# Three blocks closed without GpSimd's drain, and the last two iterations of the first hop in another order

### Which function is being tuned?

```python
edge_index = jnp.stack([src, dst])
h = jnp.maximum(_layernorm(x), 0.0)
x = x + edge_attention(h, edge_attr_16, W_msg, b_msg, W_attn, b_attn, src, dst)
#   w_m, w_a = per edge 16x16 matrices from edge_attr_16; e1 = w_m*h[src]; e2 = w_a*h[src]
#   softmax of e2 over the edges of one dst; sum of e1*softmax per dst
h = jnp.maximum(_layernorm(x), 0.0)
x = x + sage(relu(sage(h)))
#   sage(h) = (mean over edges of h[src] per dst) @ W_l + b + h @ W_r
```

### What does the change do?

Three blocks (the two of `setup` and that of `edge_softmax`) are opened with `no_gpsimd_drain=True`. The blocks of `first_hop` and `hop_and_nodes` stay as they were. In `first_hop`, TensorE turns the last iteration (`forth(48)`) ahead of `back(47)`; VectorE runs `scan(47)` and `scan(48)` with no `means` in between, and `means(47)` and `means(48)` behind both. NI is 49.

```diff
--- before.py
+++ after.py
@@ -167,7 +167,7 @@
             sem(n) for n in ("v_keep", "v_end", "v_off", "v_offn", "v_prod", "v_row", "v_srcf", "v_mask", "v_sel", "turned", "v_out"))
         stored, stacked, v_last = sem("setup_stored"), sem("stacked"), sem("v_last")
 
-        with nc.Block() as block:
+        with nc.Block(no_gpsimd_drain=True) as block:
             @block.sync
             def _(sp):
                 sp.wait_ge(filled, 1)
@@ -890,9 +890,11 @@
 
                 pe.wait_ge(cleared, 4)
                 for i in range(NI + 1):
+                    if i == NI - 1:
+                        forth(i)
                     if i >= 1:
                         back(i - 1)
-                    if i < NI:
+                    if i < NI - 1:
                         forth(i)
                     if i == NT + 1:
                         pe.wait_ge(counted, NT)
@@ -981,6 +983,9 @@
                         split_b2()
                     if i >= 1:
                         scan(i - 1)
+                    if i == NI:
+                        means(i - 2)
+                    if i >= 1 and i != NI - 1:
                         means(i - 1)
                     if i < NI - 1:
                         norm(i)
```

### What does the profiler show before the change?

One profiled execution on the slowest core, in us unless ns is written; L12 is line 12 of the kernel. 1 busy time (PEld: TensorE's weight loads), 2 busy tenths in 40 slices (PEclk: granted clock), 3 DMA queues, 4 the chain that ended last, 5 costly groups with the idle time before them and its releaser, 6 DMA issues. The chain is left out here.

```text
span 2781.5 us, 30840 instructions
## 1 busy us (share of the span) xinstructions
PE 1840.1 (66%) x6019; PEld 1033.3 (37%) x6019; DVE 1760.0 (63%) x2466; ACT 1002.6 (36%) x2115; POOL 2100.6 (76%) x2120
## 2 busy tenths in 40 slices
PE   5999999999999999981222222356665645344355
PEld 2454554554545545451111111233333323222233
DVE  6999999999999999993655444322222232222222
ACT  3766776667667676660000000000000011111111
POOL 6788888888888888756777777577777777777774
PEclk9999999999999999999999999965656555555555
DMA  5331111111111111101211112111111112122222
GB/s 188 100 98 27 31 32 31 32 30 25 32 32 32 31 24 32 31 11 17 21 21 21 22 21 21 17 14 14 14 14 14 30 30 86 57 88 71 85 76 61
DMA packets 197630, 113.65 MB, mean 41 GB/s; under 512 B 142817, under 2 KB 174903, under 8 KB 196418
## 3 DMA queue, kind: packets, MB, share of 16 engines
q1 hardware_dynamic: 80892, 82.03, 9.8%
q0 software_dynamic: 62048, 19.58, 6.5%
q10 hardware_dynamic: 54502, 10.08, 2.1%
HBM read 72.00 MB, written 39.51 MB: 40 GB/s over the span
## 5 line engine op out<-in xcount | busy, mean ns | idle before, releaser
L1169 POOL DMA_INDIRECT ag_tab<-ag_all,row_t x387 | 380.6, 984 | 118.0 <-issue 117.1
L1152 POOL DMA_INDIRECT stage_all<-a_tab,g_all x384 | 362.3, 943 | 137.2 <-issue 116.8
L447 POOL DMA_INDIRECT f_tab<-f_all,row_t x392 | 391.8, 999 | 96.1 <-issue 92.8
L432 POOL DMA_INDIRECT x_all<-in_x,src_t x384 | 370.6, 965 | 120.3 <-issue 100.6
L834 POOL DMA_INDIRECT g_all<-f_tab,src_t x384 | 365.6, 952 | 117.5 <-issue 117.5
L585 PE MATMUL p_e<-rows,wts 17*128 17x512 f32 x392 | 402.9, 1129 | 30.9 <-ACT al L508 30.9
L580 PE MATMUL p_hb<-rows,wts 16*128 16x512 f32 x392 | 404.4, 1133 | 9.2 <-issue 4.7
L589 PE MATMUL p_wm<-rows,wts 17*128 17x512 f32 x392 | 401.4, 1125 | 3.6 <-DVE e L647 3.6
L600 PEld LDWEIGHTS p_f<-out_sum,ratio 128*128 128x128 f32 x1568 | 341.8, 330 | 152.4 <-issue 152.4
L600 PE MATMUL p_f<-out_sum,ratio 128*128 128x16 f32 x1568 | 352.3, 375 | 7.9 <-ACT f_all L527 7.9
L1321 DVE TENSOR_TENSOR_SCAN h_acc<-h_keep,h_acc,h_two 16x1024 f32<-16x1024 f32 x49 | 114.4, 2334 | 320.4 <-PE h_two L1254 320.4
(11 more groups left out here) (132 smaller groups left out, 3175.1 us busy)
## 6 DMA issues: line engine op xcount, KB each, us to landing
mask_b<-mask_d SPq DMA_DIRECT2D x49, 512.0 KB, 3.8
g_all<-f_tab SPq DMA_DIRECT2D x848, 0.1 KB
stage_all<-a_tab SPq DMA_DIRECT2D x848, 0.1 KB
ag_tab<-zeros SPq DMA_DIRECT2D x8, 1568.0 KB, 8.0
x_all<-ag_tab SPq DMA_DIRECT2D x23, 512.0 KB, 3.8
ag_tab<-ag_all SPq DMA_DIRECT2D x464, 0.1 KB
f_tab<-none_rows SPq DMA_DIRECT2D x8, 833.0 KB, 8.8
x_all<-in_x,src_t POOLq DMA_INDIRECT x392, 2.4
```

Of the source, the lines that this page charges most:

```text
L432: pool.indirect_dma_start(x_all[:, k, :], None, x, bass.IndirectOffsetOnAxis(ap=src_t[:, k:k + 1], axis=0)) \
L447: pool.indirect_dma_start(f_tab, bass.IndirectOffsetOnAxis(ap=row_t[:, k:k + 1], axis=0), f_all[:, k, :], None) \
L1152: pool.indirect_dma_start(stage_all[:, k, F:LK], None, a_tab, bass.IndirectOffsetOnAxis(ap=g_all[:, k, F:XW].bitcast(i32), axis=0)) \
L1169: pool.indirect_dma_start(ag_tab, bass.IndirectOffsetOnAxis(ap=row_t[:, k:k + 1], axis=0), ag_all[:, k, :], None) \
```

### How fast was the old version?

| what | before |
|---|---|
| median of 3 runs | 2782.45 us |
| profiled execution: own time / span | 2783.26 us / 2781.5 us |
| mean granted TensorE clock of the span | 0.847 |
| setup, about 0 to 22 us | GpSimd busy 9.5 us, VectorE 8.6 |
| softmax, 22 to 1262 us | VectorE busy 1220.1 of 1240, TensorE 1176.9, GpSimd 981.8 |
| between softmax and first hop, 1262 to 1272 | no engine over 0.8 us |
| first hop, 1272 to 1755 us | GpSimd busy 365.6 of 483, VectorE 254.6 |
| its end, 1755 to 1775 us | GpSimd 0.0, VectorE 8.8, TensorE 6.9 of 20 |
| second hop's gathers, 1775 to 2260 | GpSimd 366.6 of 485, granted clock 0.62 |
| scatters and nodes, 2260 to 2782 | GpSimd 376.3 of 522, granted clock 0.54 |

### Did it help?

Faster: a run takes 0.50% less time than it did.

| | before | after |
|---|---|---|
| median of the runs | 2785.75 us (6 runs, 2782.24 to 2788.83) | 2770.93 us (6 runs, 2768.23 to 2773.09) |
| ratio, 95% interval | | 0.9950 (0.9939 to 0.9961) |
| profiled execution: own time / span | 2783.26 / 2781.5 us | 2773.09 / 2771.3 us |
| mean granted TensorE clock | 0.847 | 0.845 |
| SyncE's first load of the softmax | 21.29 us | 15.07 us |

The kernel is faster by half a per cent: 14.8 us between the medians, 10.9 to 17.0 us by the interval. The medians of before moved with further runs: the first three had 2782.45 us, six have 2785.75, and 25 more, taken beside the experiments, 2784.90.

The account below looks back on a forecast made before the run. GpSimd's instruction stream was taken to bound almost everything behind the softmax, VectorE the softmax itself. 2782.45 - (5.0 + 1.2 + 2.4 = 8.6) gave 2773.9, stated as 2774.5 us, range 2770 to 2780 us in 8 of 10 cases.

Parts of the forecast that it names:

- GpSimd sets the pace behind the softmax, so an earlier start reaches the end: Behind the softmax: 384 gathers or scatters of about 1.25 us in each stage, so delaying GpSimd's first instruction moves the end.
- 5 us for this drain: Softmax to first hop: of 6.8 us left after the last scatter lands, 5 us are drain; code fetch may be in the rest.
- 1.2 us for the setup: Setup's two closes, 17.89 to 21.29 us: two barriers remain and the gathers must still land, so 1.2 us gained.
- 2.4 us for the new order of the first hop's last two iterations: End of first hop: second scan starts at about 1764.3 us, last product ends at 1769.1 instead of 1771.5, 2.4 us gained.
- The base: Whole kernel before the change: 2782.45 us, the time from which the forecast gain was subtracted.
- The other side: Softmax gap is code loading; last stage's worse scatter and load rhythm costs some 7 us, giving 2787 us; slower: 0.04.

### Why was the prediction right in its direction and too small in its size?

The forecast was 2774.5 us, 8 us less than the 2782.45 us of before, from three terms that make 8.6 us: 5.0 for the softmax block's drain, 1.2 for the setup's, 2.4 for the new order. Measured were 2770.93 us against a median of before that further runs put at 2785.75 us: 14.8 us less, ratio 0.9950 (0.9939 to 0.9961).

**The main cause is the drain that closed the softmax block.** GpSimd issues that block's last scatters alone, and every engine waits for it at the barrier. Without the drain, the idle time ahead of its next instruction fell from 8.86 to 1.57 us. With that drain alone taken away, the kernel took 2777.78 us in place of 2784.90, ratio 0.9978 (0.9969 to 0.9988): 7.1 us, about half of the whole.

**GpSimd sets the pace behind the softmax, so an earlier start reaches the end: right in the main.** With that drain alone gone, the lead was 7.17 us at the first hop's first gather and 6.78 us at the second hop's. The end of the first hop is an exception, from 22 to 30 us ahead of its last scan but one. After a last long wait for a gather (5.44 us before, 6.73 us after), VectorE and TensorE go through the rest in iterations of 8.5 us without waiting for GpSimd. An earlier start passes through that end too, as it is counted from the landing of a gather.

**5 us for this drain, since the fetch of the next block's code might take part of the gap: the first step that missed.** This term was 7.3 us (8.86 - 1.57), 2.3 us more than forecast. With that drain alone taken away, the next block's code was unchanged and the gap was 1.59 us, so a fetch of that code can't have taken up the part that went away. The landing was also put too late: the 2.1 us run from the start of the issue, so the last scatter (1261.68 us) had landed by about 1263.8, not 1264.7, and 7.7 us were left, not 6.8. In the kernel with that drain alone gone, the last scatter started at 1261.78 us and GpSimd's next work at 1264.33; 2.1 us of landing leave about 0.4 us for the close. Counted from the end of the issue (1262.74), the landing would come behind that next work, which waits for it. These 2.1 us agree with the Trainium skill, DMA: Bandwidth & Descriptors, section "Anatomy of one DMA — SWDGE (gpsimd) path", which puts the fixed part of a transfer at about 2.0 us, most of it the write's receipt.

**1.2 us for the setup, as two barriers remain and the gathers must still land: the second step that missed.** The barriers aren't behind the gathers at all any more. GpSimd's instruction stream passes them while its gathers are still being worked off: SyncE began at 15.07 us, and the last gather started at 17.19. Only the landing counts then, and the first statistics came at 20.20 us in place of 23.02, 2.8 us earlier, and the first transposes 3.1 us. The softmax's last scatter started 3.8 us earlier. With the setup's two drains alone taken away the statistics came at 20.41 us, the last scatter started 3.2 us earlier, and the median fell by 3.3 us (ratio 0.9992, 0.9982 to 1.0001). With only the first of the two taken away, in one execution, SyncE had to wait until 19.64 us.

**2.4 us for the new order of the first hop's last two iterations: right.** The second scan was to start right behind the first, at about 1764.3 us. Its 2.3 us, 0.5 us for the delayed means and 1.7 us to the last product's end make 1768.9 us, not the 1769.1 that was written, so the terms give 2.6 us. From the start of `scan(47)`, the last scan but one, to the last product's end it is 6.90 us where it was 9.57, 2.7 us less. With the order alone changed that stretch was 7.48 us, and the median fell by 2.2 us (ratio 0.9992, 0.9983 to 1.0002), which the timing alone couldn't tell from nothing.

**The base: low.** The three runs at hand had a median of 2782.45 us; 6 gave 2785.75 and another 25 gave 2784.90. The three parts by their medians, each against 2784.90, make 7.1 + 3.3 + 2.2 = 12.6 us; 2784.90 - 12.6 is 2772.3 us, 1.4 us above what was measured. That remainder is of the size by which the medians vary; the second and third part alone are not clear of noise by their times. The base that was low by 3.3 us and the sum that was short by 4 us or more pulled in opposite directions. So a gain that was sized at just over half still gave a time only 3.6 us off, 0.9 us inside the low end of the range (2770 us), and that was luck: with 2785.75 us as the base and the same terms, forecast and range would have lain 3.3 us higher, and the measured time outside the range.

**The other side, a last stage that falls into a worse rhythm: not seen.** From the second hop's first gather to the end it was 1006.4 us before and 1006.7 us after, and between 1003.2 and 1005.4 us in the four traces with one of its three parts or with one drain less. The first hop, too, varied between executions, from 489.4 to 493.8 us up to `scan(47)` in eight traces. In the profiled pair it was 3.3 us longer after the change. Some 2.5 us of that is time that single gathers take (the 360th started 451.4 us behind the first before, 453.9 us after), the rest lies in the long wait near the stage's end. That hid 3.3 us of the gain in this pair (10.2 us between the spans), and with the first hop's drain taken away as well, a change that made no difference to the time, the span was 14.8 us shorter than before.

### What carries over to other kernels?

A drain at a block's end costs its length only where its engine is the last to arrive; look at the idle time ahead of the first instruction of the next block, take off the landing of the last transfer and the close itself (about 0.4 us here), and count all that is left. Where GpSimd arrives long before the others, as at the end of the first hop here, taking the drain away brought nothing. With two blocks in a row, a drain in the second is enough to hold the others behind GpSimd's queue; what counts once both are gone is when the data land, not when the barrier is passed. The drains could go because the code waits for the transfers itself: GpSimd for its scatters at the end of the softmax block, VectorE for the setup's gathers before its first statistics.

### What did the runs show of the hardware?

- GpSimd's drain has no fixed length: about 7.3 us (8.86 - 1.57) behind a block with 776 indirect transfers that had all been waited for, at most 1.0 us behind one with 8 (2.56 - 1.57, one execution). What sets it, the number of transfers, their kind or the other work on GpSimd, is open.
- Without a drain, GpSimd's stream passes a barrier ahead of its own queued work: SyncE went on at 15.07 us, and two setup gathers, at 15.94 and 17.19 us, started after that.
- An indirect gather takes 0.94 us on GpSimd as a rule, but single ones take up to 1.47 us; over the first hop's 384 gathers that moved the busy time from 365.6 to 368.0 us between two executions with the same gathers.
